# One transformer block on one core: probability transposes by row tile, a new order of work on every engine, and weights loaded in halves

### What is the reference?

```python
x = x + attn(_layernorm(x), Qs, Qbs, Ks, Kbs, Vs, Vbs, O, Ob)   # 16 heads of 64, causal
x = x + ffn(_layernorm(x), w_gate, w_up, w_down)                # inner size 352

def fp4_linear(x, w):                       # both sides rounded to FP4 in blocks of 16
    return jnp.einsum('bsk,nk->bsn', fp4_quant_dequant(x), fp4_quant_dequant(w))
def ffn(x, w_gate, w_up, w_down):
    h = jax.nn.silu(fp4_linear(x, w_gate)) * fp4_linear(x, w_up)
    return fp4_linear(h, w_down)
```

### Which lines change?

No arithmetic is added or dropped. Each engine's slot is written as a list of small functions, and the lists are in a new order.

- **Transposes by row tile.** A bank of transposed probabilities holds the key tiles of one row chunk (`turn`, chunk n // 2) where it held one key tile of all rows. POOL tells PE after each chunk (`p_normed[c]`), in the order chunk 1, 0, 2, and the values of a pair are 20 matmuls of 128 columns where they were 8 (`values`).
- **PE's list.** Gate and up are split in two pairs with six groups of other work between them; the input's transposes stand one slot behind its normalisation (XT 28, XNORM 29); the inner rows' transposes stand a slot ahead of the down projection (FHT 1, FY 0); statistics of the input come two slots ahead of its normalisation (XSTAT 31).
- **The other lists.** DVE's rounding steps are dealt out anew, `invert(1)` stands last in its slot; ACT copies the five groups with other work between; POOL does the roots first.
- **The start.** wq, wk and wv are loaded in halves of 8 heads, with a semaphore each. The statistics of batch 0 stand ahead of the weights' split on DVE, the split of the later halves is put off, and the value projections of batch 0 run four a slot in slots -20 and -19.

The core of the diff; function bodies that only moved are left out:

```diff
-    S_CHUNKS = [[(3, 0, 512)], [(2, 0, 384), (0, 384, 128)], [(1, 0, 256)]]
-    T_CHUNKS = [[(0, 0, 512)], [(1, 0, 384), (3, 384, 128)], [(2, 0, 256)]]
...
-    LOAD, XSTAT, XNORM, XT, VPROJ, PROJ = 32, 30, 29, 29, 27, 21
-    SCORE, PT, PV, OPROJ, RES, FIN = 20, 19, 18, 18, 12, 10
-    FSTAT, FX1, FX2, FUP, FH1, FH2, FH3, FH4, FY = 9, 8, 7, 6, 5, 4, 3, 2, 1
+    CHUNKS = [[(3, 0)], [(2, 0), (0, 384)], [(1, 0)]]
...
+    LOAD, XSTAT, XNORM, XT, VPROJ, PROJ = 32, 31, 29, 28, 26, 22
+    SCORE, PT, PV, OPROJ, RES, FIN = 20, 19, 18, 18, 11, 10
+    FSTAT, FX1, FX2, FXT, FUP, FH1, FH2, FH3, FH4, FHT, FY = 9, 8, 7, 7, 6, 5, 4, 3, 2, 1, 0
...
+        def due_values(s):
+
+            n, m = s.t + VPROJ, 4 * (s.t + SCORE)
+            return [*range(m, m + 4)] * (0 <= m < NPAIR) + [n] * (NPAIR <= n < PAIRS)
...
+                    pe.wait_ge(pt_taken[4], pv + 1)
+                    for i in (3, 2, 0, 1):
+                        for j in range(i + 1):
+                            for a in range(2):
+                                at = AT[i] + P * j
+                                last = nc.tensor.matmul(to[DH * a:DH * a + DH, P * i:P * i + P],
+                                                        v1[:, pv // NPAIR % 2, j, 2 * (pv % NPAIR) + a, :],
+                                                        pT[:, pv % 2, a, at:at + P],
+                                                        start=(i == 3 and j == 0), stop=(i == 1 and j == i))
...
+                    pe.wait_ge(p_normed[c], ht + 1)
+                    to = take_bank(f"P{n}", ht, pt_taken[n], ht + 1)
+                    for a in ((n % 2,) if c < 2 else (0, 1)):
+                        for i, at in CHUNKS[c]:
+                            for j in range(i + 1):
...
+                scores(0)
+                scores(1)
+                scores(2)
+                values()
+                project(0)
+                gate_up(0)
+                turn(0)
+                turn(1)
+                project(1)
+                vproj()
+                down()
+                gate_up(1)
+                xq_turn()
+                x_turn()
+                turn(2)
+                fin()
+                turn(3)
+                hq_turn()
+                oproj()
+                turn(4)
...
-                    for dst, src in ((wq_in, wq), (wk_in, wk)):
-                        sp.dma_start(dst[:, :, :], src.rearrange("h d k -> d h k")).then_inc(ld_qk, 16)
+                    load_half(wq_in, wq, 0, ld_q)
+                    load_half(wk_in, wk, 0, ld_k)
...
-                    sp.dma_start(wv_in[:, :, :], wv.rearrange("h d k -> d h k")).then_inc(ld_v, 16)
+                    for g in range(2):
+                        load_half(wv_in, wv, g, ld_v)
+                    load_half(wq_in, wq, 1, ld_q)
+                    load_half(wk_in, wk, 1, ld_k)
...
+                x_root()
+                f_root()
+                normalise(1)
+                normalise(0)
+                normalise(2)
...
+                f_norm()
+                xq5()
+                row_max(0, 1)
+                hq8()
+                xq6()
+                row_max(0, 0)
+                hq9()
+                xq1()
+                row_max(1, 0)
...
+                queries()
+                swiglu1(0)
+                hq3()
+                invert(0)
+                xq9()
+                xq4()
+                x_stat()
+                swiglu2(0)
+                x_norm()
+                hq7()
+                swiglu1(1)
+                hq6()
+                keys()
+                swiglu2(1)
...
+                invert(1)
```

More of the change, by code:

```diff
@@ L302, in do, with scores @@
-                project(0, q_done)
-                turn_probs(0)
-                project(1, k_done)
-                turn_probs(1)
-                fx = s.due_duo(FX2)
-                if fx is not None:
-                    wait(pe, xq_set, fx + 1)
+                def scores(c):
+                    if hs is None:
+                        return
+                    if c == 0:
+                        pe.wait_ge(q_taken, hs + 1)
+                        pe.wait_ge(k_taken, hs + 1)
+                    to = [take_bank(f"S{c}{a}", hs, s_maxed[c][a], hs + 1) for a in range(2)]
+                    for i, at in CHUNKS[c]:
+                        m = P * (i + 1)
+                        for a in range(2):
+                            rows = slice(DH * a, DH * a + DH)
+                            last = nc.tensor.matmul(to[a][:, at:at + m], q_sb[rows, hs % 2, P * i:P * i + P],
+                                                    k_sb[rows, hs % 2, 0:m], start=True, stop=True)
+                    last.then_inc(s_done[c], 1)
@@ new lines, in x_turn, with fin @@
+                def x_turn():
+                    if bx is None:
+                        return
+                    pe.wait_ge(x_normed, bx + 1)
+                    to = take_bank("xT", bx, xlo_done, bx + 1)
+                    for j in range(NT):
+                        last = nc.tensor.transpose(to[:, P * j:P * j + P], xn[:, j, :], ident[:, :])
+                    last.then_inc(xt_done, 1)
+                def fin():
+                    if bf is None:
+                        return
+                    pe.wait_ge(attn_taken, bf + 1)
+                    to = take_bank("fin", bf, x1_done, bf + 1)
+                    for j in range(NT):
+                        last = nc.tensor.transpose(to[:, P * j:P * j + P], attnT[:, P * j:P * j + P], ident[:, :])
+                    last.then_inc(fin_done, 1)
@@ L505, in do @@
+                exp(0, 1)
                 exp(0, 0)
[L506 removed]
                 exp(1, 0)
[L508 to L517 removed]
@@ L518, in do @@
-                exp(1, 1)
-                if fu is not None:
-                    for j in range(2):
-                        k = 2 * fu + j
-                        wait(act, gate_done, k + 1)
-                        wait(act, gate_taken, k - 1)
-                        nc.scalar.activation(th[:, j, :], bank_at["gate", k][:, 0:NI], ACT.Tanh,
-                                             scale=0.5).then_inc(tanh_done, 1)
+                take_z()
+                exp(1, 1)
+                tanh(0)
@@ L791, in do, with queries @@
+                    nc.vector.reciprocal(rinv[:, h % 2, :, tiles], rsum[:, h % 2, :, tiles]).then_inc(r_done[c], 1)
+                def queries():
+                    if pj is None:
+                        return
                     r = pj % NPAIR
@@ L839, in _ @@
+                invert(0)
[9 more added lines that the diff above has]
+                swiglu2(1)
+                f_stats2()
+                x_low()
+                hq4()
+                invert(2)
+                residual()
+                output()
+                invert(1)
             walk(do)
```

853 lines of the change are left out of this document (456 added, 397 removed).

### What does the profiler show before the change?

One profiled execution on the slowest core, in us unless ns is written; L12 is line 12 of the kernel. 1 busy time (PEld: TensorE's weight loads), 2 busy tenths in 40 slices (PEclk: granted clock), 3 DMA queues, 4 the chain that ended last, 5 costly groups with the idle time before them and its releaser, 6 DMA issues.

```text
span 1630.5 us, 29632 instructions
## 1 busy us (share of the span) xinstructions
PE 1494.1 (92%) x9098; PEld 974.4 (60%) x9098; DVE 1092.8 (67%) x3909; ACT 1140.7 (70%) x3150; POOL 607.7 (37%) x1129
## 2 busy tenths in 40 slices
PE   4999999999999999999999999999999999999984
PEld 3656565666556666666666656666566666666653
DVE  4775666666676776676666676666767766766666
ACT  4778676776777777677676777767777776777751
POOL 2444343343343344333433433433433443343420
PEclk9999999999999999999999999999999999999996
DMA  4000000000000000000000000000000000000000
GB/s 104 1 1 1 1 1 11 11 10 11 11 1 11 11 11 10 3 9 10 11 10 11 1 11 11 11 11 11 1 11 11 11 10 1 11 4 11 5 11 13
DMA packets 34124, 17.12 MB, mean 11 GB/s; under 512 B 7512, under 2 KB 33968, under 8 KB 33968
## 3 DMA queue, kind: packets, MB, share of 16 engines
q1 hardware_dynamic: 33968, 15.24, 3.6%
HBM read 11.04 MB, written 4.19 MB: 9 GB/s over the span
## 4 chain that ended last, share of the span: by engine, by line
PE 60%; ACT 15%; DVE 13%; issue 11%; DMA 0%; DVEq 0%; POOL 0%; SPq 0%; POOLq 0%
PE bank L244 13%; PE bank L228 13%; ACT sc L484 9%; PE bank L286 9%; PE bank L373 6%; PE bank L209 4%; PE bank L211 4%; PE bank L210 4%; PE bank L362 3%; DVE sc L634 3%; ACT pT L499 2%; DVE xn L819 2%; ACT zT L516 2%; DVE ha L681 1%; DVE negmax L634 1%
## 5 line engine op out<-in xcount | busy, mean ns | idle before, releaser
L445 POOL TENSOR_SCALAR sc<-sc,rinv 128x512 f32<-128x512 f32 (+3 forms) x1024 | 555.6, 562 | 775.7 <-DVE rinv L647 772.3
L484 ACT ACTIVATE sc<-sc,negmax 128x512 f32<-128x512 f32 (+3 forms) x1024 | 566.8, 554 | 313.5 <-DVE negmax L634 311.0
L634 DVE CUSTOM_DVE_ANT_0 sc<-bank,mask 128x512 f32<-128x512 f32 (+3 forms) x1024 | 466.7, 480 | 280.2 <-PE bank L228 280.2
L244 PE MATMUL bank<-ident,sc 128*128 128x128 f32 x2560 | 364.8, 277 | 44.8 <-DVE hh L688 38.6
L244 PEld LDWEIGHTS bank<-ident,sc 128*128 128x128 f32 x2560 | 307.9, 143 | 106.5 <-DVE hh L688 45.4
L499 ACT ACTIVATE pT<-bank 128x512 f32<-128x512 f32 x512 | 301.6, 591 | 73.6 <-PE bank L244 73.5
L228 PE MATMUL bank<-k_sb,q_sb 64*128 64x512 f32 (+3 forms) x2048 | 311.9, 443 | 1.6 <-DVE q_sb L797 1.5
L286 PE MATMUL bank<-pT,v 128*64 128x512 f32 (+3 forms) x2048 | 303.9, 439 | 0.1
L228 PEld LDWEIGHTS bank<-k_sb,q_sb 64*128 64x128 f32 x2048 | 166.8, 187 | 191.0 <-issue 156.2
L286 PEld LDWEIGHTS bank<-pT,v 128*64 128x64 f32 x2048 | 135.6, 136 | 181.4 <-issue 160.0
L484 ACT ACTIVATION_READ_ACCUMULATOR sc<-sc,negmax 128x1 f32 x1024 | 193.7, 189 | 0.0
(11 more groups left out here) (115 smaller groups left out, 1734.7 us busy)
## 6 DMA issues: line engine op xcount, KB each, us to landing
x_in<-ttn_normalized_resid_pre SPq DMA_DIRECT2D x16, 256.0 KB, 3.0
x<-ttn_normalized_resid_pre SPq DMA_DIRECT2D x16, 256.0 KB, 3.0
out_x<-y_out SPq DMA_DIRECT2D x32, 128.0 KB, 1.9
wq_in<-in_L_attn_Qs SPq DMA_DIRECT2D x1, 512.0 KB, 5.0
wk_in<-in_L_attn_Ks SPq DMA_DIRECT2D x1, 512.0 KB, 6.8
wv_in<-in_L_attn_Vs SPq DMA_DIRECT2D x1, 512.0 KB, 4.5
wo_sb<-in_L_attn_O SPq DMA_DIRECT2D x1, 512.0 KB, 5.7
wd_in<-in_L_ffn_w_down SPq DMA_DIRECT2D x1, 176.0 KB, 2.5
```

The source lines that it names most:

```text
L244: last = nc.tensor.transpose(to[:, dst:dst + P], sc[:, ht % 2, a, src:src + P], ident[:, :])
L445: last = nc.gpsimd.tensor_scalar(p, p, rinv[:, h % 2, a, i:i + 1], 1.0, ALU.mult, ALU.mult)
L484: last = nc.scalar.activation(p, p, ACT.Exp, scale=-1.0, bias=negmax[:, he % 2, a, i:i + 1], accum_out=rsum[:, he % 2, a, i:i + 1])
L634: last = nc.vector.tensor_tensor_reduce(out=sc[:, h % 2, a, S_AT[i]:S_AT[i] + m], in0=bank_at[f"S{c}{a}", h][:, at:at + m], in1=mask[:, SE ...
```

### How long did it take before?

| | |
|---|---|
| median of three runs | 1631.4 us (1627.17 to 1633.46) |
| the profiled execution, its own time | 1632.34 us |
| span of its trace, first to last instruction | 1630.5 us |
| mean granted TensorE clock | 0.979 of full speed |
| busy share of the span | PE 92%, ACT 70%, DVE 67%, PEld 60%, POOL 37% |

### What did the forecast say?

PE, busy 92% of the span, sets the time, so gains come from its stalls, head and tail: 1632.3 − 56 − 16 − 51 + 4 − 3 + 22 = 1532 us, range 1502 to 1585.

### Did it help?

New time over old: 0.9255, so faster.

The changed kernel takes 1509.99 us (median of four runs, 1509.04 to 1510.21) where the kernel before took 1632.33 beside it (1627.17 to 1633.46): ratio 0.9255, 95% interval 0.9234 to 0.9276. Faster, as forecast, by 122 us where 100 were forecast; 1510 lies in the range, near its lower end of 1502.

What follows compares the result with a forecast made beforehand.

Steps and rivals of the forecast that it cites:

- the tail: End of the kernel, led by DVE and latencies: its order hardly changes, 0, ±3 us.
- Gate slots, −56: 29 slots with gate and up: splitting them on PE ends the wait for DVE's product, 1.93 us each.
- Down slots, −16: 14 slots with the down projection: a slot between transposes and projection ends the wait for ACT's copy, 1.14 us each.
- Input slots, −51: 14 slots with the input's transposes: a slot behind normalisation, the wait and the 1.2 GHz stretch go.
- Values, +4: Values of each pair as 20 windows of 128 columns, weight loads hidden: +0.03 us a pair, × 128.
- Rival C: Weight loads of the values' 20 windows come into the open: slower, 1879 us; chance 0.07.
- The start, −3: Head of the kernel: first scores at 20.0 us, 10 earlier, but value projections owed later; net between 0 and −10.
- New waits, +22: 28 gate slots: two DVE rounding steps meet POOL's burst, 0.39 us more each, if DVE has no slack.
- full block: Upper end of the new waits: each rounding step waits out one POOL piece of 0.70, 39 us, total 1549.
- A: DVE late in all 128 pair slots, as POOL's bursts slow a two-input step: 50 us more, 1582; chance 0.10.
- B: Special slots keep their idle time, PE now waiting for POOL's chunk 1: 1633 us, no change; chance 0.05.

Runs made afterwards that it cites:

- the run with the old groups: Changed kernel with its probability transposes grouped by key tile of all rows again and values as eight long matmuls: 1507.50 us, ratio 0.9243.
- the run with three parts and the old start: Kernel before with DVE's products earlier, the input's transposes a slot later and the down projection a slot later, all else unchanged: 1533.36 us, ratio 0.9407.
- The doses: Changed kernel with one more DVE instruction, result unused, in each gate slot: 1526.13 us with 704 columns, 1515.11 us with 256.
- the fourth part on the kernel before: Kernel before with products, input's transposes and down projection moved, plus PE's second gate and up pair, ACT's second tanh and DVE's first product half later: 1516.67 us.

### Why was the prediction right, and where it was off?

**Direction and bound: right.** PE set the time, and the gain is what left PE's stalls in special slots. Without its last term the sum gives 1532 − 22 = 1510, which is what was measured. Two of the small terms are off in opposite ways, which helps: the start's 3 did not come, and the tail, put at nothing within 3, gained 2.9.

**Gate slots, −56: the size right, the reason half right.** Slots fell by 1.91 and 1.92, against 1.93 and 1.94. But the prediction gave all of it to the split on PE. By the order of PE's list the split leaves the first pair's banks just as far behind their projections (between the two pairs stand two groups, keys and values, and not the six groups that the list of the change names); what brought the first product forward is its new place on DVE. Moving the products alone took 0.88 from each gate slot; taking the split back gave 0.63 and 1.29 of it up again, for the banks of the second pair. That the whole size came out is in part luck: the change also moves the products, for which the sum had no term. (Four projections at the 0.59 of the earlier trace rows are 2.36, not 2.38; it changes nothing here.)

**Down slots, −16: right.** The pair of slots that share inner transposes and down projection went from 13.12 + 10.01 to 10.68 + 11.39, 1.06 less; the forecast 1.14 holds but for the longer values in both.

**Input slots, −51: right.** 16.48 + 10.00 became 10.68 + 11.92, 3.88 less in the common kind. That the gains of this step and of the down projection meet in one slot was seen in two runs: 38 and 29 alone.

**Values, +4: right.** Twenty windows with weights of their own take as long as the long passes, here in PE's timeline of the changed kernel:

```profile
801.50 2.40 PE L256 MATMUL bank<-pT,v 128*64 128x128 f32 x40
...
803.83 0.50 PE L203 MATMUL bank<-x_hi,wq_hi 128*128 128x512 f32 x1
```

The record is 2.40 long where that in the earlier trace rows is 2.38; from its start to the next line, 2.33 us for 20 windows, a window is 0.117. By the run with the old groups the difference is 0.035 a pair. Rival C is refuted: no weight load came into the open.

**The start, −3: the first scores right, the gain not seen.** First scores came at 19.07 where 20.0 was worked out, and the load of batch 1 was what they waited for. But of the 7.2 won up to slot -4, 1.5 belong to the gate slot -6 and 4.3 to the input's transposes in slot -5, and the run with three parts and the old start begins slot -6 0.9 earlier than the changed kernel (in part because the new order projects queries and keys one slot earlier). So the halves and the new head of the queues are worth about nothing by themselves, as far as runs tell that do not put in the start alone; the load of batch 1, issued early, then brings 4.7. The lower end of 1502 leaves out the values' +4 and takes the tail with +3; with the terms' own ends it would be 1500.

**New waits, +22: the step that failed.** It took 0.39 in each of two rounding steps, 28 times, "if DVE's slack there is nil". Of the steps that stand beside POOL's burst one did grow, in DVE's timeline of the changed kernel:

```profile
801.07 1.37 DVE L976 SCALAR_TENSOR_TENSOR hq_y<-hq_e,hq_y 128x704 f32<-128x704 f32 x1
...
802.97 0.92 DVE L985 TENSOR_TENSOR hq<-hq_y,hq_scale 128x704 f32<-128x704 f32 x1
803.82 0.55 DVE L744 CUSTOM_DVE_ANT_0 sc<-bank,mask 128x384 f32<-128x384 f32 x1
```

0.88 became 1.37 in this slot, 1.02 in most slots with the output's transposes and 1.11 on average; the other is 0.92 here and 0.88 there. So the two steps together took 0.53 and 0.14 more, not 0.78. The burst paid as well; in POOL's timeline a 512-column piece takes 1.33, where it took 0.70 in the earlier trace rows, and a 256-column piece 1.18, where the next takes 0.48:

```profile
801.67 1.33 POOL L503 TENSOR_SCALAR sc<-sc,rinv 128x512 f32<-128x512 f32 x1
...
802.98 1.18 POOL L503 TENSOR_SCALAR sc<-sc,rinv 128x256 f32<-128x256 f32 x1
804.14 0.48 POOL L503 TENSOR_SCALAR sc<-sc,rinv 128x256 f32<-128x256 f32 x1
```

But PE paid nothing: slots are 12.41, what their work needs. The doses show why: the slack was not nil. From its shortest, 2.26, DVE's stretch can grow by 0.6 before a slot does, and POOL's burst took 0.49 of that in one kind of slot and 0.10 in the other. Even the forecast's 0.78 would by that have cost some 0.2 a slot, 5 in all (an estimate from these rows). It is no wide margin: 0.55 more on DVE cost 0.42 in every second gate slot. And elsewhere the new order takes such meetings away: the two steps of the input's rounding that took 0.77 and 0.57 on average before (L741, L747) take 0.40 each now (L867, L904), and DVE's busy time as a whole went from 1092.8 to 1100.8 only.

The Trainium skill ("SBUF — State Buffer", "Who interferes with whom") calls the ports that DVE and GpSimd share an exclusive lock. The trace agrees here better than the prediction granted: 802.44 is where the long step ended, the POOL piece that was due at 801.67 ended at 803.00, as if it stood still for most of the rest of that step. The 17 us more that the prediction worked out for a full block did not come.

**Rivals A and B** did not come in the changed kernel: plain slots, of which only a few at the head are left, are 10.03, a steady slot with the inner transposes added is 10.68, and the wait for POOL's chunks occurs once. B's mechanism is real, as the fourth part on the kernel before shows, where it cost 8 us.

### What carries over to other kernels?

Price a stall by the length of the slot in which it stands against the slot's work without waits, not by the idle time in the records, and look in the same slot for the shorter wait that it hides. Before crediting a reordering to the engine that waited, count the work between the two uses of the buffer on that engine: if it did not change, the gain belongs to the engine that frees the buffer. Do this for each buffer by itself: here the first pair's banks and the second pair's had different answers. A new notification per piece earned nothing where the consumer arrived after the whole was done. And before a delay on an engine off the critical path is priced, give it as a dose and see at what length the slot begins to grow.

### What had not been expected of the hardware

The granted clock does not follow from the length of one wait. In the run with DVE's products moved, PE waited as long for the normalised input in one batch as in another (2.11 and 2.13 us); in windows over the two slots one ran on at 1.00, one fell to 0.90 on average:

```profile
760.73:776.18 15.45, 12.90 (x86) 8.77 (x85) 10.28 (x35) 9.52 (x26) 10.40 (x19) 1.00 0.00 1
857.05:873.51 16.46, 14.33 (x86) 10.32 (x86) 10.29 (x35) 9.78 (x26) 10.38 (x19) 0.90 0.01 1
```

Nor do the 0.02 decide it: seven of its steady batches show 2.13, and three of these fell. Of twelve steady batches nine fell before the change, four in this run, six with the down projection moved, none where the wait was gone. These are counts of one execution each; the granted clock averaged over all executions goes the same way, with 0.981 before, 0.985, 0.987 and 0.990. So a stall on PE of this length is a risk of 1.0 us (15.46 and 16.47) to 1.6 (13.44 and 15.06), and not a fixed price; what decides between the two was not found.
